# The three bf16 parts of the node scores of a graph attention kernel are summed in PSUM instead of on VectorE

## What was changed

Each step's single product with 24 columns becomes three products with the same 128x128 matrix and 8 columns each, which add to the same eight PSUM columns; VectorE copies 120 numbers where it reduced 360 to 120.

```diff
+THIRDS = 3
 ...
                     for k in range(K):
-                        last = nc.tensor.matmul(
-                            p_node[:, k * 6 * HEADS:(k + 1) * 6 * HEADS],
-                            turned01[:, k * P:(k + 1) * P],
-                            g.scores[:, bass.ds(blk[k], 1), :, :].rearrange("p a t h -> p (a t h)"),
-                            start=True, stop=True)
+                        for t in range(THIRDS):
+                            last = nc.tensor.matmul(
+                                p_node[:, k * 2 * HEADS:(k + 1) * 2 * HEADS],
+                                turned01[:, k * P:(k + 1) * P],
+                                g.scores[:, bass.ds(blk[k], 1), t, :].rearrange("p a h -> p (a h)"),
+                                start=t == 0, stop=t == THIRDS - 1)
                     last.then_inc(node_ok, 1)
 ...
                         dve.wait_ge(node_ok, n + 2)
-                        w.step(dve, dve.tensor_reduce(
-                            d, p_node[:, 0:6 * KH].rearrange("p (k t h) -> p k h t", k=K, t=3),
-                            AX.X, ALU.add))
+                        w.step(dve, dve.tensor_copy(flat(d), p_node[:, 0:2 * KH]))
```

## The program it belongs to

```python
h = (x @ W).reshape(n_nodes, Hh, Cc)            # Hh = 4 heads, Cc = 64
a_src = (h * att_src).sum(-1)
a_dst = (h * att_dst).sum(-1)
alpha = leaky_relu(a_src[src] + a_dst[dst])
m = jax.ops.segment_max(alpha, dst, num_segments=n_nodes)
e = jnp.exp(alpha - m[dst])
denom = jax.ops.segment_sum(e, dst, num_segments=n_nodes)
w = e / jnp.clip(denom, 1e-16)[dst]
out = jax.ops.segment_sum(w[:, :, None] * h[src], dst, num_segments=n_nodes)
```

## Baseline

| | before |
|---|---|
| median of three runs | 7560.39 us |
| profiled execution, its own time | 7568.9 us |
| its span | 7567.1 us |
| mean granted clock of TensorE | 0.749 |
| busy: PE, PEld | 4676.3, 3360.1 us |
| busy: DVE, ACT, POOL | 4400.4, 3077.4, 4211.6 us |
| products of `node_scores` (L758), all three layers | x2655, 350.7 us busy, 194 ns each |
| reduction on VectorE (L876) | x177, 525/532/535 ns (min, median, max) |

### Profiler output for the unedited kernel

How to read it: one execution, slowest core, us unless ns; L and a number is a source line. 1 busy time by engine, 2 the same in 40 slices (tenths; PEclk the granted TensorE clock), 3 DMA queues, 4 the chain that set the end, 5 groups by cost and what they waited for, 6 DMA issues and landing times. The chain is left out here.

```text
span 7567.1 us, 108191 instructions
## 1 busy us (share of the span) xinstructions
PE 4676.3 (62%) x17068; PEld 3360.1 (44%) x17069; DVE 4400.4 (58%) x15255; ACT 3077.4 (41%) x11915; POOL 4211.6 (56%) x4426
## 2 busy tenths in 40 slices
PE   4566666604444457677777557777769997444443
PEld 2344444403333346344444334444438886333332
DVE  2577777774444447677777657777772111545546
ACT  1566666600000004577777447777763332000000
POOL 0566666517777740667777247677740002777774
PEclk9777777757677778677777667777779998676776
DMA  4545554423333321444444344444444444333333
GB/s 110 149 139 143 145 142 141 126 89 105 105 105 105 104 76 65 128 126 128 129 128 130 104 128 127 126 131 127 127 116 160 164 169 143 105 104 105 105 104 94
DMA packets 446604, 918.31 MB, mean 121 GB/s; under 512 B 83769, under 2 KB 270406, under 8 KB 446182
## 3 DMA queue, kind: packets, MB, share of 16 engines
q0 software_dynamic: 211632, 594.38, 28.6%
q1 hardware_dynamic: 234565, 320.40, 12.9%
HBM read 721.94 MB, written 168.54 MB: 118 GB/s over the span
## 5 line engine op out<-in xcount | busy, mean ns | idle before, releaser
L714 POOL DMA_INDIRECT sb_a_rows<-gat_rows,sb_src_rows x2637 | 2524.4, 957 | 1757.5 <-issue 1237.3
L818 ACT ACTIVATE sb_a_rows<-sb_a_rows,sb_a_ex 128x65 f32<-128x65 f32 x10548 | 2546.4, 335 | 5.7
L785 PE MATMUL ps_a_psum<-sb_a_rows,sb_a_onehot 128*128 128x268 f32 x5274 | 2071.3, 540 | 454.2 <-DVE sb_a_onehot L830 281.4
L1069 PE MATMUL ps_a_psum<-sb_a_rows,sb_a_onehot 128*128 128x256 f32 x3516 | 1076.8, 476 | 1304.4 <-DMA sb_a_rows<-node_rows,sb_src_rows 724.4
L785 PEld LDWEIGHTS ps_a_psum<-sb_a_rows,sb_a_onehot 128*128 128x128 f32 x5274 | 1247.5, 259 | 1027.3 <-DVE sb_a_onehot L830 618.8
L1069 PEld LDWEIGHTS ps_a_psum<-sb_a_rows,sb_a_onehot 128*128 128x128 f32 x3516 | 829.1, 245 | 1552.5 <-issue 1323.2
L1056 POOL DMA_INDIRECT sb_a_rows<-relation_rows,sb_rel_rows x879 | 836.2, 951 | 1034.6 <-ACTq L1046 766.9
L1100 DVE TENSOR_TENSOR sb_sums<-sb_sums,ps_a_psum 128x256 f32 x1758 | 736.3, 419 | 767.0 <-PE ps_a_psum L1069 747.1
L830 DVE TENSOR_SCALAR sb_a_onehot<-sb_iota_f,sb_place 128x128 f32<-128x128 f32 x2637 | 766.8, 291 | 690.7 <-issue 611.4
L849 DVE TENSOR_TENSOR sb_sums<-sb_sums,ps_a_psum 128x268 f32 x2460 | 1060.5, 431 | 64.4 <-PE ps_a_psum L785 27.6
L1056 POOL DMA_INDIRECT sb_a_rows<-node_rows,sb_src_rows x879 | 834.5, 949 | 455.5 <-issue 267.6
(11 more groups left out here) (193 smaller groups left out, 3413.8 us busy)
## 6 DMA issues: line engine op xcount, KB each, us to landing
relation_rows<-sb_rel_out SPq DMA_DIRECT2D x98, 1024.0 KB, 4.4
sb_a_turned<-edge_to_node SPq DMA_DIRECT2D x118, 480.0 KB
sb_a_rows<-gat_rows,sb_src_rows POOLq DMA_INDIRECT x2637
sb_a_places<-places_in_block SPq DMA_DIRECT2D x59, 480.0 KB
edge_to_node<-sb_a_turned SPq DMA_DIRECT2D x59, 480.0 KB
gat_rows<-sb_p_rows SPq DMA_DIRECT2D x21, 938.0 KB, 4.4
sb_f_own_rows<-gat_rows SPq DMA_DIRECT2D x21, 938.0 KB
sb_a_rows<-node_rows,sb_src_rows POOLq DMA_INDIRECT x879
```

Source lines behind the costliest of these rows:

```text
L714: pool.indirect_dma_start(out=G[:, q % SLOTS, k, :], out_offset=None, in_=g.table, in_offset=bass.IndirectOffsetOnAxis(ap=g.rows[:, q * K ...
L785: nc.tensor.matmul(p_sum[:, k % OHS, 0:ROW], onehot[:, k % OHS, :], G[:, b, k, :], start=True, stop=True).then_inc(summed, 1)
L818: last = act.activation(part, part, ACT.Copy, scale=ex[:, b, k * HEADS + h:k * HEADS + h + 1])
L1069: nc.tensor.matmul(p_sum[:, k % OHS, 0:DIM], onehot[:, k % OHS, :], G[:, b, k, :], start=True, stop=True).then_inc(summed, 1)
```

## Forecast, written ahead of the run

The prediction took VectorE's own sequence to bound the attention-layer batches. It summed 7560 + 210 (first layer) + 5 (the other two layers) = 7775 us, range 7640 to 7940.

## Measured

New time over old: 1.0682, so slower.

The kernel takes 8079.59 us after the change (median of four runs, 8077.06 to 8080.04) and 7563.58 us before it (7558.81 to 7567.78) in the same runs: ratio 1.0682, 95% interval 1.0663 to 1.0700, or 516 us more. The forecast was 7775 us, 7640 to 7940.

A forecast was written before the change was run, and what follows sets the result against it.

The forecast's parts named there:

- The first layer: First-layer batches: 30 more products lie on the path, 3.8 - 0.26, about 3.6 us longer each, 59 x 3.6 = 210 us.
- the 0.26 us a batch: VectorE, every batch: a copy of 0.27 us replaces the 0.53 us reduction, saving 46 us in 177 batches.
- The second and third layer: 118 batches of these layers: added products and saved copy time about cancel, -30 to +60 us, +5 taken.
- the products run ahead: Second and third layer: products end near 3204.3 us, before the reduction starts at 3208.08, leaving slack.
- 3.8 us more just fills that slack: Second and third layer: the added products fit before the reduction; only the turning of scores comes some 0.5 us later.
- VectorE's idle time at the start of a batch: Attention layers: VectorE sits 7.06 us in issue before its next turn while the block numbers are loaded.
- VectorE's own sequence: Attention layers: VectorE works nearly without a gap and bounds the batch, so any delay within its turn lengthens the batch.
- The pace: TensorE's products: 128 ns each, set by weight load and instruction, not columns; 30 more cost 3.8 us a batch.
- address work for every product: TensorE's products: a pace slowed by it would cost both kinds of layer; sets the range's upper end, 7940 us.
- The other side: Three products with one matrix pass at a fraction of 128 ns, 45 in little over 2 us: 7530 us; chance of faster 0.07.

## Review

### Why the prediction was wrong

The kernel became slower, as was forecast, but by 516 us and not by 215, so the time of 8080 us lies above the range of 7640 to 7940.

**The main cause of the measured time.** In each batch TensorE does 45 products where it did 15, and each takes its moving columns at a place that a block number in a register decides. TensorE's sequencer has one address instruction for every one of these products, 7965 in the whole kernel where there were 2655. An address instruction with its product comes every 127 ns (45 in 5.70 us; before the change 15 in 1.92), and products without one hide behind it. With one address for the three products of a step (2655 address instructions again), 45 products took 1.96 us and the kernel 7545.79 us, against 8079.59 us with three addresses. VectorE waits for the products: 508.1 us in the whole kernel, 46.4 before.

**The first layer: 210 us forecast, 216 measured.** There the products can start only when VectorE has made the edge-to-node matrix, and VectorE wants the result right behind them. 30 more at 127 ns are 3.8 us, and the trace shows a wait of 3.80 us before the copy. This step held. Its size did too, though the 0.26 us a batch that the prediction took off for the copy did not come in this layer (see below): 216 us in 58 batches are 3.7 us a batch.

**The second and third layer: 5 us forecast, 303 measured. This is the step that failed.** The prediction said that "the products run ahead" there, and that "3.8 us more just fills that slack". It took the slack from one batch, in which the reduction started 3.7 us after the last product. Read over 58 batches of the second layer, that distance was 0.9 us in the middle, below 3.8 us in four of five, and close to nothing in one of five. Two such batches of the kernel before, from its timeline:

```profile
3345.22 1.98 PE L758 MATMUL ps_a_pnode<-sb_scores,sb_a_turned 128*128 x15 [3.11 <-issue]
...
3348.12 0.53 DVE L876 TENSOR_REDUCE sb_a_node_scores<-ps_a_pnode 128x120 f32<-128x360 f32 x1
...
3407.32 1.98 PE L758 MATMUL ps_a_pnode<-sb_scores,sb_a_turned 128*128 x15 [3.08 <-issue]
3409.33 0.53 DVE L876 TENSOR_REDUCE sb_a_node_scores<-ps_a_pnode 128x120 f32<-128x360 f32 x1 [0.82 <-PE ps_a_pnode L758]
```

The reduction stands 0.9 us behind the products in the first and right behind them in the second. Where this slack comes from could have been seen too. The prediction read VectorE's idle time at the start of a batch from one batch, as 7.06 us, and put it down to the loading of the block numbers. It is close to the longest of a sequence that goes from 1.5 to 7.1 us and is 4.0 us on average, in the kernel before and after alike. The load itself, on VectorE's sequencer, takes at most 3.4 us (columns: count, then min/median/max in ns):

```profile
L685 DVEq TENSOR_LOAD <-sb_block_of x177: 1542/3386/3410, 258.7 to 5642.7; - x177
```

Idle times over 3.7 us stand only at the first of the three batches of a loop pass, where up to 3.5 us more pass before the load starts. In the second layer before the change the reduction started 0.04 us after the end of the products where VectorE's idle time had been 1.5 us, 0.6 to 3.0 us after it where the idle time had been 3.3 us, and 3.7 to 6.6 us after it where it had been over 6 us. So 3.8 us of slack were there in about one batch of five. With the 58 distances, 3.8 us more of products cost 2.0 us a batch; the waits for the turned scores and for the sums behind them, some 0.4 us each, go on top, and the copy's 0.25 us comes off. That is about 2.6 us, and 2.6 us a batch was measured (152 us in 58). That the place of the products costs, and not TensorE's load, was shown by doing the same 45 a batch ahead: spread over ten steps these two layers took 1177 and 1175 us, 5 and 11 less than before the change, and as one block behind another step 1476 and 1481 us, where before the change they took 1182 and 1186 us and with the change 1334 and 1337.

**What bounds a batch: half right.** The prediction called it "VectorE's own sequence", so that whatever VectorE saves or waits shortens or lengthens the batch. Delays did lengthen it. The saving came through only by a third: with 15 products of one part and the copy the kernel gained 14 us, where 177 times 0.25 us would be 44. In the first layer VectorE waited 35.4 instead of 18.5 us for sums of TensorE and gained nothing.

**The pace: its size right, its cause wrong.** The prediction took 128 ns a product "to be that of the weight load and the instruction". With a quarter of the weights (32 columns instead of 128) in 30 of 45 products, the 45 still took 5.70 us and the kernel 8076.53 us. The Trainium skill, in "TensorE: Matmul & The Clock Gate", section "LDWEIGHTS (loading the stationary operand)", puts a weight load at the number of columns divided by 1.2 ns, which gives as an estimate 107 ns for 128 columns and 27 ns for 32. With the first the trace agrees (a median of 104 ns in the change), with the second it does not: in the run with 32 columns those loads took 100 ns on average and those of 128 columns 102. Here the measurement decides. The prediction also kept "address work for every product" for its upper end, as something that might come on top; it was already in the 128 ns, and where two of three products had none, those two added next to nothing.

**The other side.** The strongest way to a time that is not slower was named as three products in a row with one matrix going through "at a fraction of 128 ns", ending at 7530 us. The mechanism exists: with one address for three products 45 took 1.96 us, 44 ns each, and the kernel 7546 us. The same page of the Trainium skill says in section "Wait — 56ns, not 53.3ns?" that the start-to-start distance of matmuls never drops below about 25 ns, however few the columns. The trace of this run agrees: the shortest distances between the starts of two of these products are 24 to 25 ns. The mechanism did not act in this change because each part had an address of its own.

### What to carry to other kernels

Where a small product takes an operand by a register, count address instructions and not products or columns: in this kernel a split that gives each piece an address of its own costs 127 ns a piece, and one that shares the address next to nothing. Before slack is put into a sum, read it in a dozen batches and not in one, above all where one engine's start is staggered against the other's. Work that is moved to an engine with idle time is free only where it does not stand as one block in front of what the other engine waits for next.

### What the runs showed of the hardware

- A TensorE address instruction with its product comes every 127 ns, whatever the product: 8 or 24 moving columns, 32 or 128 columns of weights. TensorE's clock matters little: the 15 loads of the kernel before took 1.88 us in the middle where the granted clock was 1.0 (2.4 GHz) and 1.90 us where it was 0.5 (1.2 GHz). With one address for three, or with two of three at a fixed place, 45 weight loads of 128 bf16 columns and 45 products of 8 columns pass in 1.91 to 1.96 us in the batches shown.
- The duration in a weight load's row says little about its cost: its median was 104 ns where the loads came every 127 ns and also where 45 of them fitted into 1.96 us.
- Loading 15 block numbers into registers of VectorE takes 3.4 us, in about a quarter of the batches 1.5 us, and VectorE stands idle meanwhile. What makes the difference was not tried, nor what fills the up to 3.5 us before the load at the first batch of a loop pass. In the second layer before the change a transfer of the instruction queue starts within the idle time in 18 of 19 such batches and in 1 of the 39 others; that it is the cause is not shown.
